# Layer 3: the maximum over eight chunks in pieces of 2, 3 and 3 in place of 2, 4 and 2

## The chip, the cores and the metric

The kernel runs on one core of a Trainium2 chip. The metric is the time of one execution on the device in microseconds (us), as the median over runs.

## The reference

Four layers follow each other; each adds the result of a small conditioning network and a feed-forward network to x, which is 16 x 256 x 256. The change lies in the feed-forward part of layer 3, whose two linear layers work on values that are rounded to eight bits, with one scale for each token:

```python
def act_quant(x):
    scale = 127.0 / jnp.clip(jnp.max(jnp.abs(x), axis=-1, keepdims=True), 1e-05)
    return jnp.clip(jnp.round(x * scale), -128, 127) / scale
...
h = bit_linear(x, w1)                      # 256 -> 1024
h = depthwise_conv1d(h.transpose(0, 2, 1), conv_w, conv_b)   # three taps along the tokens
h = jax.nn.silu(h.transpose(0, 2, 1))
return bit_linear(h, w2)                   # 1024 -> 256
```

For the second linear layer, each token needs the largest of its 1024 absolute values in h before any of them can be scaled and rounded.

## The kernel before

Layer 3 takes the 16 sequences in eight pairs, 512 tokens at a time. Its work on a pair has three stages that a software pipeline runs for three different pairs in one step: front (f: the results of layer 2, the adapter, the norm, the eight-bit input), back (b: first product, convolution, SiLU) and tail (o: scale, second product, result). Each engine has a hand-written order of the parts of a step, the function `body(o, b, f)` in its block; between engines only semaphores order the work.

The 1024 hidden values lie as eight chunks of 128 partitions in the tile `s`, which is 128 partitions x 8 chunks x 512 tokens of float32, so that the same token of two neighbouring chunks is 512 values (2 KB) apart. ScalarE writes a chunk at a time: `gate` (L1662) for chunks 0 to 6, `middle_tap` and `gate_outer` (L1668, L1672) for chunk 7, with two of its taps on VectorE (L1781, L1783). The count `s_ready` tells how many chunks are complete.

The largest value is found in two steps. VectorE first reduces over chunks, for each partition and token (`largest`, L1869): the view "p c n -> p n c" puts the chunk innermost, so that the instruction reads the values of one token from all chunks of the piece, one after the other, then those of the next token. Part 0 writes `tops0`; parts 1 and 2 write `tops1`, and after each of these `join` (L1874) takes the larger of both tiles into `tops0`. TensorE then turns `tops0` (`turn_largest`, L2032, into bank 4), and VectorE reduces over what were the partitions (`hidden_scale`, L1879 to L1889, whose tile `diag2` is `tops1` again). TensorE spreads the scale over the partitions (`spread_scale`, L1957 on tops and ones), VectorE multiplies the chunks by it (`times_scale`, L1893), ScalarE casts them (L1676), and the second product follows (L1957 on wq and q).

In VectorE's order of a step, part 0 of `largest` stands among the multiplications of the tail; part 1 and its join are the last of the step, behind the norm of the front (L1815 to L1852), `outer_taps`, `result` (L1900) and `lower_input` (L1858). Part 2 and its join are the first of the next step, for the same pair, which has become its tail. Then come two `lower_hidden` (L1773). In TensorE's order of a step, the first two parts of the first product and `put_back` (L1957 on yp and put, 32 matmuls) stand ahead of `turn_largest`, and the convolution of chunk 0 right behind it.

```python
PARTS = (slice(0, 2), slice(2, 6), slice(6, HC))
...
dve.wait_ge(s_ready, HC * b + chunks.stop)
```

Of the kernel before, what the change touches and what calls it, by code (L numbers as in the profile page):

```python
# [26 lines left out]
HC = HID // P  # L27
# [59 lines left out]
def layers_0_and_1(nc, t, scratch, keep):  # L87
# [3 lines left out]
    with ExitStack() as ctx:  # L91
# [167 lines left out]
        LOS = 3 * KD  # L259
        PARTS = 3  # L260
        XA = KD + 2
# [121 lines left out]
        def _(act):  # L383
# [16 lines left out]
            def keep_input(n):  # L400

                act.wait_ge(du_ready, PARTS * n + 1)
                nc.scalar.copy(yres[:], xc[:, :, :, 1:S + 1]).then_inc(yres_ready, 1)
# [5 lines left out]
            def hidden0(n, e):  # L409
                act.wait_ge(h0_done, E * n + e + 1)  # L410
                if e >= 2:
                    act.wait_ge(hg_ready, PARTS * (E * n + e - 1))
                nc.scalar.activation(hid0[:, e % 2, :], bank[e % 2][:], ACT.Gelu).then_inc(h0_ready, 1)  # L413
# [68 lines left out]
        def _(dve):  # L482
# [3 lines left out]
            def reaction(n, piece):  # L486
# [30 lines left out]
                if piece == 6:  # L517
                    dve.wait_ge(du_ready, PARTS * n + 1)
                    nc.vector.tensor_copy(du_part[:, 0, :, :], du[:]).then_inc(du_ready, 1)
                if piece == 7:  # L520
                    dve.wait_ge(du_ready, PARTS * n + 2)
                    nc.vector.tensor_tensor(du_part[:, 1, :, :], du[:], du_part[:, 0, :, :].bitcast(F32), ALU.subtract).then_inc(du_ready, 1)
# [58 lines left out]
            def gated(n, e):  # L581
                dve.wait_ge(h0_ready, E * n + e + 1)
                dve.wait_ge(gb_done, E * n + e + 1)
                nc.vector.tensor_tensor(hid0[:, e % 2, :], hid0[:, e % 2, :], bank[2][:], ALU.mult).then_inc(hg_ready, 1)
                dve.wait_ge(hg_ready, PARTS * (E * n + e) + 1)
                nc.vector.tensor_copy(hg_part[:, 0, e % 2, :], hid0[:, e % 2, :]).then_inc(hg_ready, 1)  # L586
# [896 lines left out]
def layer_3(nc, t, scratch, keep, out):  # L1483


    with ExitStack() as ctx:
# [274 lines left out]
        def _(dve):  # L1761
# [96 lines left out]
                    nc.vector.tensor_tensor(xh_part[:, 1, k, :], bank[6 + k][:], xh_part[:, 0, k, :].bitcast(F32), ALU.subtract).then_inc(xlo_ready, 1)  # L1858

            HALF = HC // 2  # L1860
            PARTS = (slice(0, 2), slice(2, 6), slice(6, HC))
            JOINS = 4

            def largest(b, part):
# [300 lines left out]
```

## Time and profile before

| | |
|---|---|
| median of 3 runs (lowest to highest) | 1400.22 us (1399.88 to 1402.01) |
| the profiled execution: its time, its span | 1396.55 us, 1394.7 us |
| granted clock of TensorE, mean | 0.934 |
| busy: PE, PEld, DVE, ACT, POOL | 87%, 67%, 71%, 45%, 23% |
| layer 3, from its first DMA to the end | 1032 us to 1394.7 us |
| `largest` (L1869), 24 instructions | 30.5 us in 8 with four chunks, 20.1 us in 16 with two |

PE is TensorE's matmuls, PEld its weight loads, DVE VectorE, ACT ScalarE, POOL GpSimd. A busy share is a mean over four layers with different limits; what a change in layer 3 is worth has to be read from that stage: its steady steps of 37.86 us each, then the two steps at the end in which there is less and less work left to overlap.

### The profile page before, as it was taken

How to read it: one execution, taken by the hardware profiler on the slowest of the kernel's cores; microseconds unless marked ns; L12 is line 12 of the kernel's file. 1: busy time of each engine (PE TensorE's matmuls, PEld its weight loads, DVE VectorE, ACT ScalarE, POOL GpSimd, SP SyncE). 2: the span in 40 equal slices, each digit the busy share in tenths (PEclk: the TensorE clock that was granted, in tenths of full speed). 3: DMA queues.
4: the chain of work that ended last, by engine and by line, in shares of the span. 5: the costliest groups of instructions: out<-in, count | busy, mean ns of one | idle time of the engine just before them, and what ended most of it. 6: DMA issues, size and time to landing. Idle time of an engine off the chain costs nothing. (4 is left out here: it accounts for less than half of the span.)

```text
span 1394.7 us, 18985 instructions
## 1 busy us (share of the span) xinstructions
PE 1207.5 (87%) x6034; PEld 930.7 (67%) x6034; DVE 989.3 (71%) x1885; ACT 628.1 (45%) x1136; POOL 327.1 (23%) x282
## 2 busy tenths in 40 slices
PE   0989999999999999868369899999965999999984
PEld 0666767676767676646138688888864777777763
DVE  6768696969687877452586965555545789999885
ACT  1123434353524344433174445555643565655552
POOL 3121323223131413030315243333312111111000
PEclk9989999999999999968659999999987999999997
DMA  4321222121212020100202211111024222222100
GB/s 133 121 62 61 61 76 61 46 91 46 76 59 77 24 68 24 68 16 0 87 17 106 91 61 61 42 49 61 1 66 101 69 63 65 69 74 79 35 16 31
DMA packets 55593, 84.09 MB, mean 60 GB/s; under 512 B 13005, under 2 KB 45789, under 8 KB 51189
## 3 DMA queue, kind: packets, MB, share of 16 engines
q1 hardware_dynamic: 48608, 75.12, 17.6%
q10 hardware_dynamic: 6932, 8.30, 1.8%
q8 instruction: 29, 0.48, 0.1%
q14 instruction: 24, 0.19, 0.0%
HBM read 74.75 MB, written 8.65 MB: 60 GB/s over the span
## 5 line engine op out<-in xcount | busy, mean ns | idle before, releaser
L1462 DVE TENSOR_TENSOR hid_lo<-hid,hid_hi 128x512 fp32r<-128x512 f32 x128 | 94.5, 743 | 96.4 <-ACT hid_hi L1373 96.2
L1315 PE MATMUL bank<-w2hi,hid_hi 128*128 128x256 f32 x512 | 130.4, 287 | 4.3 <-ACT hid_hi L1373 4.3
L1957 PE MATMUL bank<-hc_part,taps 128*128 128x512 f32 x504 | 134.1, 411 | 0.0
L1372 ACT ACTIVATE hid<-bank 128x512 f32<-128x512 f32 x128 | 76.4, 597 | 127.7 <-PE bank L1298 127.7
L1315 PE MATMUL bank<-w2lo,hid_hi 128*128 128x256 f32 x512 | 128.8, 284 | 0.0
L413 ACT ACTIVATE hid<-bank 128x512 f32<-128x512 f32 x64 | 38.1, 596 | 190.8 <-PE bank L747 185.4
L747 PE MATMUL bank<-hg_part,wproj 128*128 128x512 f32 x384 | 114.8, 434 | 8.5 <-DVE hg_part L586 4.3
L1957 PEld LDWEIGHTS bank<-hc_part,taps 128*128 128x128 f32 x504 | 94.6, 193 | 23.6 <-issue 3.2
L1315 PEld LDWEIGHTS bank<-w2hi,hid_hi 128*128 128x128 f32 x512 | 98.2, 192 | 15.4 <-ACT hid_hi L1373 7.6
L747 PE MATMUL bank<-du_part,wfc 128*128 128x512 f32 x384 | 106.1, 418 | 0.3 <-DVE mean_r L603 0.3
L747 PE MATMUL bank<-xa_part,w 128*128 128x512 f32 x384 | 100.8, 402 | 4.5 <-DVE xa_part L723 4.2
L1315 PEld LDWEIGHTS bank<-w2lo,hid_hi 128*128 128x128 f32 x512 | 98.2, 192 | 5.0
L747 PE MATMUL bank<-hg_part,w 128*128 128x512 f32 x384 | 101.1, 399 | 0.3
L1267 POOL TENSOR_TENSOR w2hi<-w2e,ones 128x256 fp32r<-128x256 f32 x64 | 50.9, 795 | 204.9 <-PE bank L1319 163.2
L747 PEld LDWEIGHTS bank<-hg_part,wproj 128*128 128x128 f32 x384 | 70.4, 198 | 41.6 <-DVE hg_part L586 14.3
L1319 PE MATMUL bank<-w2hi,hid_lo 128*128 128x256 f32 x512 | 84.9, 288 | 10.0 <-DVE hid_lo L1462 9.3
L468 ACT ACTIVATE hid<-bank,b 128x512 f32<-128x512 f32 x64 | 44.1, 689 | 104.8 <-PE bank L747 104.0
L747 PEld LDWEIGHTS bank<-du_part,wfc 128*128 128x128 f32 x384 | 77.1, 203 | 19.0 <-DVE mean_r L603 0.3
L378 POOL TENSOR_TENSOR xa_part<-y,xa_part 128x512 fp32r<-128x512 f32 x16 | 20.2, 1285 | 296.1 <-ACT xa_part L475 296.1
L747 PEld LDWEIGHTS bank<-xa_part,w 128*128 128x128 f32 x384 | 72.6, 191 | 25.0 <-DVE xa_part L723 4.4
L735 DVE TENSOR_TENSOR hg_part<-hid,hg_part 128x512 fp32r<-128x512 f32 x64 | 44.2, 691 | 60.3 <-ACT hg_part L469 60.3
L747 PEld LDWEIGHTS bank<-hg_part,w 128*128 128x128 f32 x384 | 70.8, 188 | 22.6 <-ACT hg_part L469 3.5
(262 smaller groups left out, 2673.4 us busy)
## 6 DMA issues: line engine op xcount, KB each, us to landing
w1raw<-in_L_ffn_w SPq DMA_DIRECT2D x8, 1024.0 KB, 5.5
w2raw<-in_L_ffn_w SPq DMA_DIRECT2D x8, 1024.0 KB, 4.9
w1e<-in_L_ffn_w SPq DMA_DIRECT2D x8, 1024.0 KB, 4.8
w2e<-in_L_ffn_w SPq DMA_DIRECT2D x8, 1024.0 KB, 4.8
places_b<-places SPq DMA_DIRECT2D x32, 256.0 KB, 4.7
xc<-in_xp SPq DMA_DIRECT2D x32, 129.0 KB, 2.2
xu<-in_xp SPq DMA_DIRECT2D x32, 128.0 KB, 2.2
xd<-in_xp SPq DMA_DIRECT2D x32, 128.0 KB, 2.3
```

Of the source, the lines that this page charges most:

```text
L378: nc.gpsimd.tensor_tensor(eo_part[:, 1, o, :], eo[:, o, :], eo_part[:, 0, o, :].bitcast(F32), ALU.subtract).then_inc(lo_ready, 1)
L413: nc.scalar.activation(hid0[:, e % 2, :], bank[e % 2][:], ACT.Gelu).then_inc(h0_ready, 1)
L468: nc.scalar.activation(hid1[:, c % 2, :], bank[c % 2][:], ACT.Gelu, bias=b1[:, c:c + 1])
L735: nc.vector.tensor_tensor(hid1_part[:, 1, c % 2, :], hid1[:, c % 2, :], hid1_part[:, 0, c % 2, :].bitcast(F32), ALU.subtract).then_inc(h1_ ...
L747: return nc.tensor.matmul(out, lhsT, rhs, start=start, stop=stop)
L1267: nc.gpsimd.tensor_tensor(w2hi[:, c, :], w2e[:, c * D:(c + 1) * D], keep["ones"][:, 0:1].to_broadcast([P, D]), ALU.mult).then_inc(w2hi_rea ...
L1315: nc.tensor.matmul(sums_of(place, i), hid_hi[:, g % 2, i * P:(i + 1) * P], wpart[:, c, :], start=c == 0 and i % 2 == 0 and wpart is w2hi, ...
L1319: m = nc.tensor.matmul(sums_of(place, i), hid_lo[:, g % 2, i * P:(i + 1) * P], w2hi[:, c, :], start=False, stop=c == HC - 1 and i % 2 == 1)
L1372: nc.scalar.activation(hid[:, g % 2, :], bank[g % 2][:], ACT.Gelu_apprx_tanh)
L1462: nc.vector.tensor_tensor(hid_lo[:, g % 2, :], hid[:, g % 2, :], hid_hi[:, g % 2, :].bitcast(F32), ALU.subtract).then_inc(lo_ready, 1)
L1957: return nc.tensor.matmul(out, lhsT, rhs, start=start, stop=stop)
```

## The change

Part 1 takes the chunks 2 to 4 in place of 2 to 5, and part 2 the chunks 5 to 7 in place of 6 and 7. The number of instructions, their order on each engine and all counts of semaphores stay as they are; only the size of two reductions in each pair changes, and part 1 waits for five complete chunks in place of six.

```diff
             HALF = HC // 2
-            PARTS = (slice(0, 2), slice(2, 6), slice(6, HC))
+            PARTS = (slice(0, 2), slice(2, 5), slice(5, HC))
             JOINS = 4
```

## Rows read from the trace of the kernel before

**Rows 1.** Windows: busy us (xinstructions) of PE, PEld, DVE, ACT, POOL; clock; DMA; GB/s.

```profile
1190.00:1228.00 38.00, 37.12 (x197) 29.51 (x197) 35.01 (x69) 22.53 (x40) 6.03 (x5) 1.00 0.26 77
```

**Rows 2.** Chain that ended last, in time, one steady step: start us, us, what.

```profile
1183.60 3.79 DVE tops L1869
...
1187.41 0.70 DVE tops L1874
...
1188.13 1.27 DVE tops L1869
...
1189.43 0.70 DVE tops L1874
...
1190.27 0.63 PE bank L2032 x4
...
1195.92 12.94 PE bank L1957 x55
...
1208.89 0.59 ACT hc_part L1656
...
1228.13 0.63 PE bank L2032 x4
```

**Rows 3.** Waits of PE, 1130 to 1320 us: total us, times, longest.

```profile
PE bank L2032 <- DVE tops L1874: 3.3, 5, 0.7
```

**Rows 4.** Timeline of PE around `turn_largest`: start, us, what, [idle before <-releaser].

```profile
1114.85 0.60 PE L2032 MATMUL bank<-ident,tops 128*128 128x128 f32 x4
...
1185.63 3.99 PE L1957 MATMUL bank<-yp,put 128*128 128x256 f32 x32
...
1341.68 1.09 PE L2032 MATMUL bank<-ident,tops 128*128 128x128 f32 x4 [4.41 <-DVE tops L1874]
...
1374.47 1.09 PE L2032 MATMUL bank<-ident,tops 128*128 128x128 f32 x4 [6.08 <-DVE tops L1874]
```

**Rows 5.** Reductions on DVE, by form: busy us, mean ns | idle before, releaser.

```profile
L1869 DVE TENSOR_REDUCE tops<-s 128x512 f32<-128x2048 f32 x8 | 30.5, 3812 | 0.0
L1869 DVE TENSOR_REDUCE tops<-s 128x512 f32<-128x1024 f32 x16 | 20.1, 1256 | 16.6 <-ACT s L1662 16.1
...
L1840 DVE TENSOR_REDUCE small<-x3t 128x4 f32<-128x1024 f32 x8 | 9.7, 1212 | 0.0
...
L1430 DVE TENSOR_REDUCE wstat<-y_all 128x1 f32<-128x2048 f32 x2 | 4.6, 2286 | 0.1
```

**Rows 6.** `largest` alone: min/median/max ns; then timeline of DVE, first and last steps.

```profile
L1869 DVE TENSOR_REDUCE tops<-s x24: 1230/1262/3862, 1087.5 to 1372.4; 128x512 f32<-128x1024 f32 x16, 128x512 f32<-128x2048 f32 x8
...
1112.97 0.69 DVE L1874 TENSOR_TENSOR tops<-tops 128x512 f32<-128x512 f32 x1
...
1334.99 3.76 DVE L1869 TENSOR_REDUCE tops<-s 128x512 f32<-128x2048 f32 x1
...
1367.89 3.65 DVE L1869 TENSOR_REDUCE tops<-s 128x512 f32<-128x2048 f32 x1
...
1372.37 1.23 DVE L1869 TENSOR_REDUCE tops<-s 128x512 f32<-128x1024 f32 x1
```

**Rows 7.** Timeline of ACT: chunk 7 complete, steady step.

```profile
1184.18 0.71 ACT L1672 ACTIVATE s<-s,conv 128x512 f32<-128x512 f32 x1
```

**Rows 8.** Timeline of PE: idle times and what followed; then one window, as rows 1.

```profile
1049.97 1.09 PE L2000 MATMUL bank<-ident,x 128*128 128x128 f32 x8 [1.47 <-DVE x L1798]
...
1104.58 1.09 PE L2024 MATMUL bank<-ident,x3t 128*128 128x128 f32 x8 [3.26 <-ACT x3t L1681]
1105.43 3.90 PE L1957 MATMUL bank<-hc_part,taps 128*128 128x512 f32 x9
...
1190.65 2.37 PE L1957 MATMUL bank<-hc_part,taps 128*128 128x512 f32 x9
...
1342.42 3.33 PE L1957 MATMUL bank<-hc_part,taps 128*128 128x512 f32 x9
...
1048.00:1052.00 4.00, 1.80 (x14) 1.34 (x13) 0.69 (x1) 1.92 (x4) 0.00 (x0) 1.00 1.10 225
```

## The prediction

> **What bounds the kernel now.** I read four views: windows and chain for what ends last in layer 3, the waits of TensorE for how much of VectorE's time is on the path, and the reductions by form for their price.
>
> A steady step of layer 3 lasts 37.86 us (from one `turn_largest` at 1190.27 to the next at 1228.13 [rows 2]). In 38 us TensorE is busy for 37.12 and VectorE for 35.01 [rows 1]: neither has room. The chain shows how they share the step. From 1190.27 it runs on TensorE, by its convolutions and first products, up to a cast of ScalarE at 1208.89; then on VectorE, through the norm and the rest of its order, to part 1 of the maximum (3.79 us), its join (0.70), part 2 (1.27), its join (0.70); then TensorE turns the maximum at 1228.13 and the round begins again [rows 2]. So both reductions and both joins are on the path, and VectorE hands over without a pause.
>
> The hand-over is close, however. TensorE has its own work up to the end of `put_back` (1185.63 + 3.99 = 1189.62 [rows 4]) and then waits for the maximum until 1190.27. These waits sum to 3.3 us in the five steady steps, 0.66 each [rows 3]. This makes the step lopsided: VectorE's lateness is paid in full, while of its earliness only 0.66 us a step can be had. In the first step, at 1114.85, TensorE does not wait: the join had ended at 1112.97 + 0.69 = 1113.66 [rows 4, 6], 1.2 us before. In the last two steps, with less work on TensorE, it waits 4.41 and 6.08 us [rows 4], so there both signs count in full.
>
> **The change part by part.** Per pair it takes away one reduction over four chunks (2048 values of each partition) and one over two (1024), and puts in two over three (1536 each). There are eight pairs. Joins, orders, queues, DMAs and counts stay, and the values read stay at 2560 for the two parts together, so all hangs on what a value costs.
>
> *Moved waits, at nothing.* Part 1 waits for one chunk less, but VectorE never sat idle ahead of the 2048 form (0.0 us [rows 5]): what is ahead of it in VectorE's order hides that wait, and without this cover it could only gain. Part 2 waits for chunk 7 as before. In the steady step shown that chunk is complete at 1184.18 + 0.71 = 1184.89 [rows 7]. Part 1 starts at about 1183.6 [rows 2], and even a part 1 of 1.8 us and a join of 0.70 end at 1186.1, so this wait stays covered too.
>
> *The price of a value.* Two reductions over contiguous values give a base: 1024 take 1212 ns and 2048 take 2286 [rows 5], so (2286 - 1212) / 1024 = 1.049 ns for each value and 1212 - 1074 = 138 ns for the instruction. Less 138:
> - two chunks: median (1262 - 138) / 1024 = 1.10 ns, least (1230 - 138) / 1024 = 1.07 [rows 6]: hardly above contiguous, although each value lies 2 KB from the one before.
> - four chunks: most (3862 - 138) / 2048 = 1.82 ns [rows 6], which I take for the steady steps; 1.77 (3.76 us) and 1.71 (3.65 us) in the two last ones.
>
> Between two and four chunks the price rises by 66%, and no row has three. Bounds for a three-chunk reduction in a steady step are therefore 138 + 1536 x 1.10 = 1825 ns at the two-chunk price and 138 + 1536 x 1.82 = 2931 ns at the four-chunk price. The middle of the rows is (1262 + 3862) / 2 = 2562.
>
> *Which end.* A cost that came with each output (512 in either form) or with the far step would show at two chunks, where there is next to none. It looks like something that keeps up with two alternating places and loses all four. A second sign points the same way. From the last step, where the other engines are nearly idle, to a steady one, four chunks go up by 3862 - 3645 = 217 ns, two by 1262 - 1230 = 32. Per value that is 0.106 against 0.031 ns, a factor of 3.4; so four chunks reach for the memory several times as often per value, as if hardly any value came with its neighbour's fetch. If what holds the places is a pair, the third place loses all three as the fourth loses all four. I take the four-chunk price.
>
> The Trainium skill, Advanced Engine Details and Errata, section Memory Cachelines, states that SBUF is read in lines of 16 bytes, that a line wants at least two hits to hide its latency, and that an access to a different line each time is penalised. Taken to the letter, it would charge two chunks as it charges four, and the sum below would be nothing, as 2560 strided values stay 2560; the 1.10 ns of two chunks speaks against that, and the 1.82 of four agrees with the penalty.
>
> *The sum.* Steady pair: 2 x 2931 - (3862 + 1262) = +738 ns, on the path in each of five steps: 5 x 0.738 = 3.69 us. Last but one: 2 x (138 + 1536 x 1.77) = 5.71, against 3.76 + 1.23 = 4.99: +0.72. Last: 2 x (138 + 1536 x 1.71) = 5.53, against 3.65 + 1.23 = 4.88: +0.65. The first pair is hidden by its slack of 1.2 us; without this cover it would cost another 0.7. In all 3.69 + 0.72 + 0.65 = +5.1 us.
>
> *TensorE's clock.* TensorE's steady wait would grow from 0.66 to 1.4 us. Before 1049.97 it sat idle for 1.47 us, and the granted clock of 1048 to 1052 stayed at 1.00 (2.4 GHz) [rows 8]. After 3.26 us nine matmuls took 3.90 us against 2.37 in a steady step [rows 8], the lower level. So I cost the clock at nothing in the steady steps; in the last two it falls already.
>
> Against the profiled execution: 1396.55 + 5.1 = 1401.65 us. That execution lies 3.7 us under the median of the runs shown; moved to the median, the forecast is 1400.22 + 5.1 = **1405.3 us**, slower by 0.36%. About 0.2% (2.8 us) is what a measurement of this kernel can tell from no change. The forecast's own range is 1402.8 to 1407.5: below, a three-chunk price halfway to the middle value (about 1.7 ns a value); above, one a tenth over that of four chunks (2.0 ns, +1.3 us in a steady pair), in part.
>
> **The rivals.**
>
> *Three chunks go at the two-chunk price (faster).* The place is part 1 and part 2 alike: if what keeps two places also keeps three, each reduction takes 1825 ns and a pair 3.65 in place of 5.12, so VectorE hands over 1.47 us sooner. The point from which it decides: 2562 ns; below that the pair gets shorter. For it: the two-chunk rows show that alternation alone costs nothing, and nothing in the trace says that the limit is two and not three. Against it: the capacity would have to lie exactly between three and four. The gain is capped: in a steady step TensorE becomes the bound after 0.66 us, 3.3 in five. In the last two steps it is full: 4.99 - 2 x (138 + 1536 x 1.07) = 1.43 and 4.88 - 3.56 = 1.32. Sum -6.1 us: 1394.2 us. If the shorter idle time of the last but one step (4.41 - 1.43 = 3.0 us) also kept the clock up, the matmuls behind it would gain 3.33 - 2.37 = 0.96 us [rows 8] and 0.46 in `turn_largest` (1.09, against 0.63 [rows 4, 2]): 1392.7. But 3.26 us of idle already cost the clock, so I count on 1394.2.
>
> *The price rises in step with the chunks (no change).* With three halfway between, a pair costs 2 x 2562 = 5124 against 5124, and the time is 1400.2 us. For it: no row excludes a gradual loss. Against it: from contiguous values to two chunks the price rises by 0.05 ns only, from two to four by 0.72, which is no even slope. Values from about 2.4 to 2.7 us end here as well.
>
> **How the numbers follow.** Four-chunk price, 0.52; two-chunk price, 0.33; in between, 0.15. The forecast is that of the first. Range 1393.5 to 1407.5: it takes in nearly all of the first case, the whole of the in-between, and more than half of the faster one, leaving out its lower end and a price well over that of four chunks, together under 2 in 10. Faster by over 0.2%: 0.33; within 0.2%: 0.15; slower: 0.52.
>
> **What would show it.** In the profile of the changed kernel, L1869 has 16 instructions with 1536 values: about 2.9 us in steady steps and 2.8 in the last two if I am right, 1.8 in the first rival, 2.6 in the second. The wait of `turn_largest` in the steady steps goes from 3.3 us to about 7, to nothing, or stays. The step goes from 37.86 to 38.6 us, to 37.2, or stays. I am wrong if the reductions take under 2.7 us; if they take 2.9 and the step is not longer, my reading of the path is.

## The result

The changed kernel takes 1389.12 us (median of 7 runs, 1386.53 to 1390.37) against 1400.22 us before (7 runs, 1394.99 to 1402.49). The ratio is 0.9922, with a 95% interval of 0.9901 to 0.9943: 8 to 14 us faster. The forecast was 1405.3 us, slower; the time lies under its range of 1393.5 to 1407.5.

The price of three chunks is the first thing to read. Reductions on DVE by form, changed kernel, with the columns of [rows 5]:

```profile
L1869 DVE TENSOR_REDUCE tops<-s 128x512 f32<-128x1536 f32 x16 | 30.7, 1921 | 1.1 <-ACT s L1672 0.6
L1869 DVE TENSOR_REDUCE tops<-s 128x512 f32<-128x1024 f32 x8 | 10.1, 1257 | 16.6 <-ACT s L1662 16.6
```

Three chunks take 1921 ns: (1921 - 138) / 1536 = 1.16 ns a value. By their means in [rows 5], two chunks cost 1.09 and four 1.79 (the 1.10 and 1.82 of the prediction are a median and a maximum), so three are next to two. Parts 1 and 2 of a pair together fall from 5.12 to 3.85 us in a steady step.

What became of the 1.27 us shows in the waits of PE over the whole of layer 3, and in its timeline around `turn_largest` in a steady step. Of the changed kernel:

```profile
PE bank L2032 <- DVE tops L1874: 8.3, 2, 5.0
```

```profile
1183.35 3.99 PE L1957 MATMUL bank<-yp,put 128*128 128x256 f32 x32
1187.18 0.60 PE L2032 MATMUL bank<-ident,tops 128*128 128x128 f32 x4
...
1191.51 1.04 PE L2000 MATMUL bank<-ident,x 128*128 128x128 f32 x8
```

and the row of the kernel before that answers to the last one:

```profile
1194.89 1.04 PE L2000 MATMUL bank<-ident,x 128*128 128x128 f32 x8
```

The five steady waits of [rows 3] are gone; two waits are left, in the last two steps. From the start of `put_back` to `turn_largest` it is now 1187.18 - 1183.35 = 3.83 us, against 1190.27 - 1185.63 = 4.64 before [rows 4, 2]. From there to the transposes of the front (L2000) it is 1191.51 - 1187.18 = 4.33 us, against 1194.89 - 1190.27 = 4.62. What stood in this second stretch shows in the waits of the weight loads. PEld from 1130 to 1320 us, kernel before:

```profile
PEld bank L2000 <- DVE x L1798: 2.2, 5, 0.4
PEld bank L1957 <- DVE tops L1887: 2.1, 5, 0.4
```

In the same view of the changed kernel the second of these, the wait of the spread for the scale, is gone, and the first is 1.4 us. Weight loads overlap the matmuls (29.83 us beside 36.91 in the 37 us below), so not all of these waits are lost time. Both stretches together give -0.81 - 0.29 = -1.10 us, and the steady step goes from 37.86 to 36.76 us. TensorE is now the bound of the step, busy for 36.91 of 37 us (windows, columns of [rows 1]):

```profile
1187.00:1224.00 37.00, 36.91 (x201) 29.83 (x201) 33.83 (x69) 22.33 (x39) 6.02 (x5) 1.00 0.25 82
```

Layer 3 from its first instruction on `put` (L1790, at 1041.0 and 1041.3) to the end of the span shrinks from 353.7 to 343.8 us, by 9.9. The starts of `turn_largest` in both timelines split this up (us; positive is slower):

| stretch | before | after | difference |
|---|---|---|---|
| first `put` to first `turn_largest` | 73.84 | 72.38 | -1.46 |
| to the second | 37.56 | 36.75 | -0.81 |
| four steady steps | 151.54 | 147.02 | -4.52 |
| to the last but one | 37.73 | 36.29 | -1.44 |
| to the last | 32.79 | 30.39 | -2.40 |
| last `turn_largest` to the end | 20.23 | 20.98 | +0.75 |

Two terms in it are TensorE's clock. In the last but one step the wait went from 4.41 to 3.27 us, and this time what followed ran at the upper level, at a granted clock of 1.00 from the start of the turn to the end of the convolution in place of 0.62 (timeline of PE, changed kernel; before it was 1.09 and 3.33 [rows 4, 8]):

```profile
1333.73 0.63 PE L2032 MATMUL bank<-ident,tops 128*128 128x128 f32 x4 [3.27 <-DVE tops L1874]
1334.11 2.35 PE L1957 MATMUL bank<-hc_part,taps 128*128 128x512 f32 x9
```

That is 1.34 of the 2.40 us: 0.36 less from the start of the turn to the convolution's, and 0.98 less from there to the start of the next matmuls (1342.42 to 1345.59 before, 1334.11 to 1336.30 now). The last +0.75 is the clock too: the final second product took 6.45 us at a granted clock of 0.55, in place of 5.71 at 0.63. The first row of the table, -1.46, is ahead of any place where TensorE waits for the maximum; it is looked at below, and so is how much of the 1.34 us belongs to the change.

### The profile page after: what moved, and what is told of

It is laid out like the page before. It is cut to its first block and busy times, and to the rows that moved or that the text cites. A ratio compares the mean times of both kernels' runs of the same rounds, so it can differ in the third digit from the quotient of the medians.

```text
span 1385.1 us, 18985 instructions
## 1 busy us (share of the span) xinstructions
PE 1202.6 (87%) x6034; PEld 928.1 (67%) x6034; DVE 979.5 (71%) x1885; ACT 628.3 (45%) x1136; POOL 326.5 (24%) x282
```

## The experiments

The first six are edits of the kernel before, the last two of the changed kernel. Since the layers ahead end at different times in runs of the same code (the first `put` lies between 1039.2 and 1052.0 us in the profiles of this study), each is read by its rows and its steady step, not by its one time. A place is one of the addresses to which a reduction comes back in turn; with chunks, there is one for each.

**Five chunks and one.** What makes four dear, their number or something about four alone?

```diff
-            PARTS = (slice(0, 2), slice(2, 6), slice(6, HC))
+            PARTS = (slice(0, 2), slice(2, 7), slice(7, HC))
```

> Parts of 2, 5 and 1 chunks. Three theories of why 2, 3 and 4 chunks cost 1.10, 1.16 and 1.82 ns a value (beyond 138 ns for the instruction). Number of places: up to three alternating places are cheap, from four on all are dear; then five cost about 138 + 2560 x 1.82 = 4.8 us. Only four is special (a matter of its being a power of two, or of addresses that coincide at four): five cost about 138 + 2560 x 1.2 = 3.2 us. A price that goes on rising with each place: over 2.2 ns a value, 5.8 us or more. One chunk alone reads contiguous values, one for each output: at most 138 + 512 x 1.05 = 0.68 us by all three.

Measured, by form:

```profile
L1869 DVE TENSOR_REDUCE tops<-s 128x512 f32<-128x2560 f32 x8 | 37.9, 4732 | 8.5 <-ACT s L1662 8.5
...
L1869 DVE TENSOR_REDUCE tops<-s 128x512 f32<-128x512 f32 x8 | 5.5, 686 | 0.5
```

(4732 - 138) / 2560 = 1.79 ns, the price of four. So the loss comes at once with the fourth place and does not grow with the fifth, as the number of places has it. The step went to 39.03 us. It also shows the wait for a late chunk, 8.5 us over eight pairs, which a part 1 up to chunk 6 has and the change has not.

**Another distance.** Do places 2048 bytes apart get in each other's way?

```diff
-        s = sb("s", [P, HC, N])
+        s = sb("s", [P, HC, N + 4])[:, :, 0:N]
```

> The kernel before, its parts 2, 4 and 2, with chunks 516 values (2064 bytes) apart in place of 512 (2048 bytes). Number of places: four stay at about 3.8 us. A matter of the step, in that places 2048 bytes apart get in each other's way: four fall to about 138 + 2048 x 1.16 = 2.5 us. Number of values for each output: 3.8 us.

```profile
L1869 DVE TENSOR_REDUCE tops<-s 128x512 f32<-128x2048 f32 x8 | 30.1, 3760 | 0.0
```

Against 3812 [rows 5]: the step between places is not it.

**Four values from two places.** The maximum over chunks 4 and 5 is left out.

```diff
+                if part == 1:
+                    view = s[:, 2:4, :].unsqueeze(1).to_broadcast([P, 2, 2, N]).rearrange("p r c n -> p n r c")
+                    nc.vector.tensor_reduce(all_of(tops[1]), view, mybir.AxisListType.XY, ALU.max,
+                                            apply_absolute_value=True).then_inc(th_ready, 1)
+                else:
...
```

> Part 1 reads chunks 2 and 3 twice in turn (four values for each output from two places) and leaves the chunks 4 and 5 out of the maximum. Number of places: two places, so about 138 + 2048 x 1.10 = 2.4 us. Number of values for each output: four, so about 3.8 us.

The line is L1871 here:

```profile
L1871 DVE TENSOR_REDUCE tops<-s 128x512 f32<-128x2048 f32 x8 | 18.2, 2276 | 0.0
```

Four values for each output at 1.04 ns: the number for each output is not it either.

**Four neighbours for each output.** The same 2048 values in the order in which they lie.

```diff
+                if part == 1:
+                    view = s[:, chunks, :].rearrange("p c n -> p (c n)").rearrange("p (n r) -> p n r", r=4)
...
```

> Part 1 reads the same 2048 values one after the other, four neighbours for each output, so that it computes another maximum than over chunks. Number of places: contiguous, so about 138 + 2048 x 1.05 = 2.29 us. Number of values for each output: four, so about 3.8 us.

```profile
L1871 DVE TENSOR_REDUCE tops<-s 128x512 f32<-128x2048 f32 x8 | 18.2, 2274 | 0.0
```

That is the contiguous price, as the number of places has it. This kernel and the one ahead of it have parts 1 and 2 at 3.53 us together, 0.3 less than the changed kernel, and both have a steady step of 36.76 or 36.77 us: the same as the changed kernel. So the changed kernel had reached the floor that TensorE sets.

**How large is a place?** Four values for each output, 16 bytes apart, the next output one value on:

```diff
+                if part == 1:
+                    near = s[:, chunks, :]
+                    view = bass.AP(near.tensor, near.offset, [near.ap[0], [1, N], [4, 4]])
...
```

> Part 1 reads four values for each output that lie 4 values (16 bytes) apart, the next output one value further, so that it computes another maximum than over chunks. If what runs out is the number of different stretches of 16 bytes that are kept, four are in turn here too: about 3.8 us, though all lie close together. If it is the distance of 2 KB that costs, about 2.3 us.

and 8 bytes apart:

```diff
...
+                    view = bass.AP(near.tensor, near.offset, [near.ap[0], [1, N], [2, 4]])
...
```

> As before, but 2 values (8 bytes) apart, so that the four values of an output lie in two or three stretches of 16 bytes (another maximum than over chunks here as well). If the number of stretches of 16 bytes decides: about 138 + 2048 x 1.1 = 2.4 us. If four places of any kind are too many: about 3.8 us.

The line is L1873 in both. At 16 bytes:

```profile
L1873 DVE TENSOR_REDUCE tops<-s 128x512 f32<-128x2048 f32 x8 | 28.4, 3545 | 0.0
```

At 8 bytes:

```profile
L1873 DVE TENSOR_REDUCE tops<-s 128x512 f32<-128x2048 f32 x8 | 18.2, 2275 | 0.0
```

1.66 against 1.04 ns. All four places of the first lie within 64 bytes and are still dear; those of the second share stretches of 16 bytes and are cheap. So what counts is different stretches of memory, and of the powers of two only 16 bytes fits: with stretches of 8 bytes the second view would have four in turn like the first, and with 32 the first would have two or three like the second. The distance between places, 16 bytes or 2048, does not make them dear or cheap.

That the first is at 1.66 and not at 1.79 fits three kept stretches as well. As the outputs move on, its four stretches become the next four every four outputs; if the last three are kept, 3 of each 16 values are then found in a kept one. An estimate from the means above: 1.79 - 3/16 x (1.79 - 1.04) = 1.65 ns. Which stretch gives way was not tested.

**How much lateness is paid?** One idle instruction on VectorE ahead of the last join of the changed kernel:

```diff
                 tail(largest, 2)
+                if o is not None:
+                    nc.vector.tensor_tensor(rb2[:], rb2[:], rb2[:], ALU.max)
                 tail(join, 2)
```

> The changed kernel with one idle VectorE instruction of 0.69 us ahead of the last join: reductions and it take 3.85 + 0.72 = 4.57 us, in place of 5.12 before and 3.85 after. The steady step was 37.86 us before and 36.76 after. If all of VectorE's lateness up to 1.10 us is paid, at this hand-over and behind it: 37.86 - 0.55 = 37.3 us. If only the wait of 0.66 us at turn_largest counts, as the prediction had it: 36.76 + 0.1 = 36.9 us.

Timeline of DVE and then of PE, with two steady `turn_largest` (L2034 here) and the transposes of the front (L2002 here):

```profile
1182.88 1.94 DVE L1869 TENSOR_REDUCE tops<-s 128x512 f32<-128x1536 f32 x1
1184.73 0.68 DVE L1920 TENSOR_TENSOR rb<-rb 128x512 f32<-128x512 f32 x1
1185.33 0.68 DVE L1874 TENSOR_TENSOR tops<-tops 128x512 f32<-128x512 f32 x1
```

```profile
1182.32 3.99 PE L1959 MATMUL bank<-yp,put 128*128 128x256 f32 x32
1186.16 0.63 PE L2034 MATMUL bank<-ident,tops 128*128 128x128 f32 x4
...
1190.79 1.04 PE L2002 MATMUL bank<-ident,x 128*128 128x128 f32 x8
...
1223.25 0.63 PE L2034 MATMUL bank<-ident,tops 128*128 128x128 f32 x4
```

The step is 37.09 us, between the two expectations as written. The delay was smaller than assumed there: with nothing to wait for, the idle instruction begins before the reduction's end, and the join starts 1185.33 - 1182.88 = 2.45 us after the reduction's start, against 1185.89 - 1183.92 = 1.97 in the changed kernel. So 0.48 us were added, not 0.72. With 3.85 + 0.48 = 4.33, the theory that all lateness up to 1.10 us is paid gives 37.86 - (5.12 - 4.33) = 37.07, which is what was measured. Under the other, 4.33 is below 5.12 - 0.66 = 4.46, and the step should have stayed at 36.76. That correction was made after the run. The rows also say where the lateness is paid: from `put_back` to `turn_largest` it is 1186.16 - 1182.32 = 3.84 us, as in the changed kernel (3.83), and from there to the transposes 1190.79 - 1186.16 = 4.63 in place of 4.33. `turn_largest` itself is not late here; the hand-over behind it is.

**The hand-overs behind it.** The same idle instruction behind the join and ahead of `hidden_scale`:

```diff
                 front(residual_of_2, 0)
+                if o is not None:
+                    nc.vector.tensor_tensor(rb2[:], rb2[:], rb2[:], ALU.max)
                 tail(hidden_scale)
```

> The changed kernel with the same idle instruction behind the join, ahead of hidden_scale, where turn_largest no longer waits for it, only the spread of the scale and the turn of the front behind it. If these two hand-overs are on the path once VectorE is late, with about 0.3 us of slack in the changed kernel: a steady step of about 36.76 + 0.72 - 0.3 = 37.2 us. If only turn_largest counts: 36.76 us.

Timeline of PE, then the waits of PEld from 1130 to 1300 us (L1959 on tops is `spread_scale`):

```profile
1190.46 0.60 PE L2034 MATMUL bank<-ident,tops 128*128 128x128 f32 x4
...
1194.27 1.12 PE L1959 MATMUL bank<-tops,ones 128*128 128x512 f32 x2 [0.17 <-DVE tops L1887]
...
1227.66 0.60 PE L2034 MATMUL bank<-ident,tops 128*128 128x128 f32 x4
```

```profile
PEld bank L1959 <- DVE tops L1887: 2.4, 4, 0.6
```

`turn_largest` waits for nothing, and the step is still 37.20 us. The spread of the scale is a second hand-over on the path, and its wait stands mostly in the rows of the weight loads. That 37.2 was expected to the digit is in part luck: the idle instruction put `hidden_scale` off by 0.60 us and not by 0.72, and the slack was 36.76 + 0.60 - 37.20 = 0.16 us and not 0.3.

One account, made after the runs, fits all these steps: a step lasts as long as the longer of TensorE's 36.76 us and VectorE's own round. That round is 37.86 us before and 37.86 - 1.27 = 36.59 in the changed kernel. Adding 0.48 gives 37.07 (*late_join*: 37.09), adding 0.60 gives 37.19 (*late_scale*: 37.20). In *near16* parts 1 and 2 take 4.82 us in place of 5.12 in a steady step, which gives 37.56, and its step is 37.57.

## Why the prediction was wrong

**The step that failed** is the choice of the end: "If what holds the places is a pair, the third place loses all three as the fourth loses all four. I take the four-chunk price." Three places are kept: the reduction over three chunks took 1.92 us, 1.16 ns a value, in place of 2.93 us at 1.82. *five* and *near16* show that the loss belongs to the fourth stretch of 16 bytes, *abab* and *quads* that it is not the number of values for an output, *pitch516* and *near16* that it is not the distance. The rows of before put the limit between two and four; the pair was an assumption within these bounds.

**What led to it and held.** The observation that four chunks rise more than two from the last step to a steady one (0.106 against 0.031 ns a value) is in the rows, and a fetch for nearly every value once four places are in turn fits *near16* against *near8*; that the rise comes from busy neighbours was not tested. It says what happens once the places are lost, and nothing of how many there are; it was counted in favour of the wrong end. The Trainium skill, Advanced Engine Details and Errata, section Memory Cachelines, states that SBUF has lines of 16 bytes; *near8* and *near16* agree with that size. The Trainium skill states there a penalty for a different line at each access; here none like that of four shows for two or three lines in turn, at 1.09 and 1.16 ns against 1.79, and the measurement decides.

**The rival that came true** was mis-sized, -6.1 us for a layer that lost 9.9, of which 5.33 + 1.44 + 2.40 = 9.17 lie in the stretches where the rival gains. Its reductions came out at 1.92 us in place of 1.83 or less. The largest error is the cap on the gain in a steady step, 0.66 us. The row's idle time is counted from the modelled end of `put_back`, whereas the next matmuls, when nothing holds them, start 3.99 - 3.83 = 0.16 us before that end, so this wait was worth 0.81. And 0.29 more stood behind it: the weight loads of the spread and of the front's transposes waited for VectorE as well. I read the waits of PE and not those of PEld. TensorE's floor is 1.10 us under the step of before, as *quads* and *abab* show, whose shorter reductions gain nothing more: 5.33 us in the five steps in place of 3.3. In the last two steps the reductions gave 1.16 and 1.06, not 1.43 and 1.32. The second hand-over gave 0.29 more in the last but one step, and the clock, which I had priced at up to 1.4 us and not counted, 1.34 in the last. The reason for not counting it, that 3.26 us of idle time already cost the clock, was one reading, and other runs contradict it (below).

**Steps that held.** The reductions are on the path: 1.27 us less on VectorE moved the step by as much as TensorE allowed, and in *late_join* the step followed. The moved waits cost next to nothing: VectorE waits for chunk 7 once in the whole layer, for 0.6 us, and in a steady step TensorE no longer waits for the last join. The clock stayed at 1.00 in the steady step.

**What stays open.** Of the 9.9 us, the first -1.46 and the last +0.75 are not shown to come from the change. The stretch up to the first `turn_largest` has the clock at its lower level at the start: the first `put_back` took 6.59 us at a granted clock of 0.57 before and 5.58 in the changed kernel, which alone is 1.0 of the 1.46. *late_scale* has the changed kernel's code up to the first `turn_largest` and needs 73.82 us for the stretch, next to 73.84 before and 72.38 in the changed kernel; so runs of the same code differ here by as much. The median fell by 11.1 us, which includes what the layers ahead differ by between runs.

The 1.34 us of the clock are not shown to be the change's alone either. In the first step TensorE waits 3.25 or 3.26 us ahead of the transposes of `x3t` [rows 8] in all ten profiles. The nine matmuls behind took 3.89 or 3.90 us in the kernel before, *five*, *pitch516* and *late_scale*, 3.39 in the changed kernel, and 2.35 or 2.36 in the other five. So the length of the idle time does not by itself decide. In the last but one step the matmuls stayed at the upper level after 2.93 to 2.95 us (*quads*, *near8*, *abab*) and after 3.27 in the changed kernel, and were slowed after 3.26 in *late_scale* (3.84 us for nine) and 3.74 in *late_join* (4.19). What else decides stays open.

## What to carry to other kernels

Where two rows of a trace differ by a threshold, the value between them is not to be guessed from a mechanism that only fits both ends; forecast both ends, or cut the work so that it stays on the known side. When the view of a reduction alternates between places, count the stretches of 16 bytes in turn: here up to three ran near the price of contiguous values (1.04 to 1.16 ns) and a fourth raised it by over half. When an engine's lateness is weighed, read the waits of weight loads beside those of matmuls, and take the gap from start to start rather than from a modelled end.

## What the runs showed of the hardware

A float32 `tensor_reduce` on VectorE with a small innermost count, by the number of different stretches of 16 bytes that it reads in turn (ns a value, mean duration less 138 ns):

| what is read in turn | ns a value |
|---|---|
| four neighbours (*quads*) | 1.04 |
| two places, each twice (*abab*) | 1.04 |
| four places 8 bytes apart, two or three stretches (*near8*) | 1.04 |
| two chunks, 2048 bytes apart | 1.09 |
| three chunks | 1.16 |
| four places 16 bytes apart (*near16*) | 1.66 |
| four chunks, 2064 bytes apart (*pitch516*) | 1.77 |
| four chunks, 2048 bytes apart | 1.79 |
| five chunks | 1.79 |
